# The first attention's event order, from a search that charges a change of TensorE's mode at twice the time

**Trace summary.** How to read it: one execution, slowest core, us unless ns; L and a number is a source line. 1 busy time by engine, 2 the same in 40 slices (tenths; PEclk the granted TensorE clock), 3 DMA queues, 4 the chain that set the end, 5 groups by cost and what they waited for, 6 DMA issues and landing times. The chain is left out here.

```text
span 648.4 us, 13155 instructions; the slowest of 8 cores (641.2 to 648.4 us)
## 1 busy us (share of the span) xinstructions
PE 568.2 (88%) x4978; PEld 271.9 (42%) x4978; DVE 498.4 (77%) x1072; ACT 424.4 (65%) x973; POOL 122.2 (19%) x167
## 2 busy tenths in 40 slices
PE   2676979999999999999999999994796478989598
PEld 1431524332323323243334335451665025665497
DVE  4888668999898898989878897877486589861444
ACT  2521458999899999989898897863045026646142
POOL 3692120010201010111112212344153000000100
PEclk9877588999999999999999999996598559997699
DMA  5799760000000000000003000000229702241000
GB/s 134 201 243 157 171 144 1 2 1 2 2 1 2 2 1 3 2 2 1 2 2 131 3 2 2 4 2 2 58 61 265 158 6 64 62 147 28 0 2 9
DMA packets 36775, 33.71 MB, mean 52 GB/s; under 512 B 7236, under 2 KB 34900, under 8 KB 36452
## 3 DMA queue, kind: packets, MB, share of 16 engines
q1 hardware_dynamic: 32520, 25.52, 17.0%
q10 hardware_dynamic: 4192, 7.34, 3.7%
HBM read 21.96 MB, written 10.75 MB: 50 GB/s over the span
## 5 line engine op out<-in xcount | busy, mean ns | idle before, releaser
L1100 ACT ACTIVATE a_probs<-psum 128x512 f32<-128x512 f32 (+8 forms) x768 | 331.0, 536 | 89.8 <-PE psum L1035 50.3
L1186 DVE TENSOR_REDUCE a_part_max<-psum 128x1 f32<-128x512 f32 (+4 forms) x504 | 324.9, 701 | 47.1 <-PE psum L980 31.0
L970 PE MATMUL psum<-ks,queries 48*128 48x512 bf16 (+3 forms) x676 | 179.3, 376 | 22.5 <-DVE a_part_max L1186 12.4
L1029 PE MATMUL psum<-queries,ks 50*128 50x512 bf16 (+15 forms) x896 | 180.9, 321 | 9.3 <-DMA queries<-a_max_rows 6.8
L1051 PE MATMUL psum<-a_probs,values 128*9 128x512 f32 (+15 forms) x1792 | 170.0, 467 | 9.7 <-issue 8.2
L970 PEld LDWEIGHTS psum<-ks,queries 48*128 48x128 bf16 x676 | 49.5, 95 | 131.0 <-DVE a_part_max L1186 92.4
L1029 PEld LDWEIGHTS psum<-queries,ks 50*128 50x128 bf16 x896 | 59.9, 95 | 91.6 <-ACT a_probs L1100 62.2
L1140 POOL TENSOR_SCALAR_AFFINE_SELECT a_probs<-a_probs 128x512 f32<-128x512 f32 x64 | 40.7, 638 | 177.7 <-ACT a_probs L1100 177.5
L1051 PEld LDWEIGHTS psum<-a_probs,values 128*9 128x9 f32 x1792 | 29.6, 89 | 53.4 <-issue 33.0
L980 PE MATMUL psum<-future,rows 64*128 64x128 bf16 (+2 forms) x384 | 46.5, 221 | 0.0
L1183 DVE CUSTOM_DVE_ANT_0 xn<-psum,xn 128x512 f32<-128x512 f32 x60 | 38.5, 687 | 5.8 <-PE psum L970 4.7
(11 more groups left out here) (212 smaller groups left out, 560.2 us busy)
## 6 DMA issues: line engine op xcount, KB each, us to landing
ks<-parts SPq DMA_DIRECT2D x16, 384.0 KB, 7.7
parts<-a_probs SPq DMA_DIRECT2D x8, 384.0 KB, 7.4
queries<-parts SPq DMA_DIRECT2D x8, 384.0 KB, 6.3
parts<-a_probs SPq DMA_DIRECT2D x8, 256.0 KB, 8.0
queries<-in_tables ACTq DMA_DIRECT2D x1, 2048.0 KB, 7.9
parts<-parts SPq DMA_DIRECT2D x4, 384.0 KB, 3.6
gates<-in_wg ACTq DMA_DIRECT2D x1, 1536.0 KB, 6.8
ups<-in_wu ACTq DMA_DIRECT2D x1, 1536.0 KB, 8.1
```

The source lines that it names most:

```text
L970: ins = pe.matmul(ps[:, bank + b, m * w:(m + 1) * w], qs[rows(half, False), cq, 2 * j + pr, i * P:(i + 1) * P], ks[rows(half, False), 2 * ...
L1029: ins = pe.matmul(bank[:, m, skip:W], ks[rows(half, True), 2 * j + pr, t * P:(t + 1) * P], qs[rows(half, True), cq, 2 * j + pr, skip:W], s ...
L1100: act.activation(probs[:, k % RING, half, prs[0]:prs[-1] + 1, skip:W], ps[:, bank_of(b), :].rearrange("p (h q) -> p h q", h=HB)[:, :, skip:W],
L1186: dve.tensor_reduce(part_max[live, b, :, kc].rearrange("p (h m i) -> p h m i", h=2, m=2)[:, halves[0]:halves[-1] + 1, prs[0]:prs[-1] + 1, ...
```

**Timings so far.**

- time, median of 3 runs: 652.54 us (651.9 to 652.68)
- profiled execution: 650.52 us
- its spans, 8 cores: 641.2 to 648.4 us
- TensorE matmul busy, slowest core: 568.2 us, 88%
- VectorE busy: 498.4 us, 77%
- ScalarE busy: 424.4 us, 65%
- GpSimd busy: 122.2 us, 19%

**Computes.**

```python
x = L0_attn_x                       # 1 x 2048 x 128
xn = layernorm(x)
x = x + attention(xn) + ffn(xn)     # 16 heads of 8, causal softmax; ternary up/down with relu squared
xn = layernorm(x)
x = x + linear_attention(xn) + attention_and_experts(xn)   # 16 heads of 8, causal; 8 experts, top 2
```

```python
scores = einsum('bthd,bshd->bhts', q, k * softmax_scale) + causal_mask
context = einsum('bhts,bshd->bthd', softmax(scores), v)
```

**Patch.** One constant of the search's model, the time that it adds when TensorE goes from one mode to another:

```diff
 class Clock:
-    COLUMN, NARROW, LAND, SWITCH, SEEN = 1 / 2.4, 4, 205, 100, 54
+    COLUMN, NARROW, LAND, SWITCH, SEEN = 1 / 2.4, 4, 205, 200, 54
```

**Outcome.** Slower: a run takes 1.3% more time than it did.

The changed kernel takes 661.15 us (median, 658.77 to 662.31) against 652.61: a ratio of 1.013, 95% interval 1.0089 to 1.0171. It is slower by about 8.5 us.

The account below looks back on a forecast made before the run. ScalarE and VectorE were taken to set the pace from 100 to 250 us, TensorE's queue to limit from 300 to 400; 652.5 - 3 (merged products) + 1.5 (scores held up) = 651.0 us, range 643.5 to 659.5.

Parts of the forecast that it names:

- The price of a change: On TensorE, leaving a product's mode costs about 0.12 us and entering about as much; the search's 200 ns overstates it.
- a gain of 3 us: First attention, where TensorE limits: merged pairs of products save about 0.2 us each, 2 to 4 us, entered as 3.
- scores held up by bunches of products: A two-product bunch, about 1.9 us, delays scores beyond three activations from four banks; about half the gain lost, 1.5 us.
- 10 to 20 merges of products: Count of merged product pairs expected in the stretch that TensorE limits, worth 2 to 4 us together.
- a term put at nothing: From 100 to 250 us, ScalarE and VectorE set the pace; no order gives more than the few us ScalarE idles.
- The strongest way to the other side: Longer bunches drain score banks and maxima slots; ScalarE falls from 96% to 94%, about 656 us; chance of slower 0.36.
- taken as neutral: Second attention: uses the same constant but has few events; no term in the sum.

**Why the prediction was wrong.**

The cause of the slowdown: at 200 ns the search charges a change of TensorE's mode about twice what the trace shows for it (90 to 115 ns), and the order that it picks leaves ScalarE, the engine that sets the pace in the first half of the attention, without scores to work on. On core 7 ScalarE was busy 137.5 of the 150 us from 100 to 250, before 144.0, and the waits of its exponentials for scores rose there from 3.1 to 10.5 us; the first attention rose from 369.3 to 378.3 us on every core alike. With the first attention's order put back and only the second attention's left as changed, the kernel took 0.9961 of the time of before.

- The price of a change was read rightly. The prediction took 0.12 us for leaving a product and about as much for entering, and called 200 ns an overstatement. The start times give 115 ns for leaving and 89 to 105 for entering.
- The step that failed is the size of the loss. The prediction set a gain of 3 us against scores held up by bunches of products, and put that loss at half the gain, 1.5 us, for 651.0. The first attention became 9.0 us longer, net of whatever was gained.
- The gain came near what the order can have saved, by luck. It was to come from 10 to 20 merges of products in the later chunks, but the whole order has only 6 fewer runs of products; it has 32 fewer changes of all kinds, worth about 32 x 0.1 = 3 us of TensorE at most (an estimate). No run shows that the time was gained.
- The place was wrong too, and with it a term put at nothing. The prediction looked for the effect from 300 to 400 us, because TensorE shows 49.9 and 49.6 of 50 us there; but it shows as much from 100 to 250 (148.9 of 150), so that row can't tell the two stretches apart. Counted on core 7 from the first one, and held against the kernel before, the exponentials fall behind by 11.3 us between the 120th and the 360th and by 1.0 us from there to the 600th. Doubling the charge only until the scores of 360 exponentials are issued gave the whole loss: ratio 1.0163. The prediction held that no order can give more than a few us where ScalarE is full, and so left that stretch out of the sum; but an engine that is nearly full has little to gain there and much to lose.
- The strongest way to the other side was named rightly in its effect, and too small: ScalarE's share was to fall from 96% to 94% in the full stretch, for 656 us. It fell to 91.7% (137.5 of 150), and the time was 661.15 us, above the range of 643.5 to 659.5. That longer bunches of products do it, as the prediction had it, isn't shown.
- From "the search was told a wrong price" the prediction went on to what saved changes might be worth, and didn't ask what a search does with a wrong price. With the first attention charged 300 ns the kernel took 1.0391 of the time of before (part of that may be a lower granted clock, 0.88 from 100 to 150 us), charged 0 ns 1.0125: the error costs on both sides.
- That it was only a bad draw of the search is made unlikely, with two measured draws a side: with the beam search keeping 400 states instead of 200, 200 ns gave 1.0127 and 100 ns gave 1.0007 (0.9982 to 1.0032). The latter order keeps the first 306 of 1451 events of the kernel before.
- The second attention's order, drawn from the same constant, was taken as neutral. Alone at 200 ns it made the kernel faster, 0.9961 (0.9939 to 0.9983), about 2.5 us, and so hid a part of the loss. Why it gains wasn't found.

What stays open: exactly which placements starve ScalarE. One was seen, a job's row maxima transposed when no scores of the job before were left, so that the 2.65 us until its own scores could start lay bare and ScalarE waited 3.36 us; it wasn't tested alone. It isn't a direct trade against saved changes: from the scores of the 120th to those of the 360th exponential, where the loss is made, the changed order has 132 changes and the order before 130. Nor do the runs tell whether 100 ns is best because it is near the measured price, or because the other constants of the model were set along with it.

**What to carry to other kernels.**

A constant of a scheduling model that stands for a cost can be measured: read it from the trace (same pair of operations, with and without the change between). A "safe" overcharge isn't safe: here an overcharge of 100 ns cost 1.3% of the kernel's time, about as much as charging nothing. Judge a new order by the busy time of the engine that was full, in the stretch where it was full, not by the events saved on another. And test a search's result with a second draw at the same constant before believing that the constant did it.

**What the runs showed of the hardware.**

- A change between row halves, column groups and the whole array costs TensorE 89 to 115 ns in every pair that was compared. None shows between a product and a transpose of maxima, which the planner counts as a change: 8 x 512 columns start 863 ns ahead of either a second product or the transpose. In the trace before:

```profile
373.11 1.04 PE L1051 MATMUL psum<-a_probs,values 128*9 128x512 f32 x8
373.55 0.10 PEld L986 LDWEIGHTS psum<-identb,a_max_parts 128*32 128x32 bf16 x1 [0.32 <-issue]
373.98 0.22 PE L986 MATMUL psum<-identb,a_max_parts 128*32 128x128 bf16 x1
```

The transpose's weights load at 373.55, while the product still runs, and it starts 0.87 us after it. Row weights behind such a product come only 0.97 us after its start. In the other direction a product starts 10 ns after the transpose:

```profile
404.48 0.23 PE L986 MATMUL psum<-identb,a_max_parts 128*32 128x128 bf16 x1
...
404.49 1.08 PE L1051 MATMUL psum<-a_probs,values 128*9 128x512 f32 x8
```

Behind a projection matmul of 128 columns, though, the transpose starts 205 ns later, where another projection matmul starts after 112: there the change costs 93 ns. So this transpose, of 128 rows into 32 as a column group is, goes with the products' mode and not with the whole array's.

- The first attention's length is nearly the same on all eight cores (368.6 to 369.6 us before, 377.7 to 379.2 after), while their whole spans spread over 7.2 us before and 14.0 after: the spread comes from the stages around it, so a stage compared core by core tells 9.0 us where the spans alone would leave it in doubt.
